# Which engine makes the low parts of 24 staged tiles of attention's result: VectorE or GpSimd

**Profiler page.** How to read it: one execution, slowest core, us unless ns; L and a number is a source line. 1 busy time by engine, 2 the same in 40 slices (tenths; PEclk the granted TensorE clock), 3 DMA queues, 4 the chain that set the end, 5 groups by cost and what they waited for, 6 DMA issues and landing times.

```text
span 1822.0 us, 29397 instructions
## 1 busy us (share of the span) xinstructions
PE 1747.6 (96%) x10380; PEld 1064.2 (58%) x10380; DVE 1209.0 (66%) x2155; ACT 1319.8 (72%) x1608; POOL 1339.0 (73%) x711
## 2 busy tenths in 40 slices
PE   7999999999999999999999999999999998999998
PEld 4555555555665455556655555556655554598887
DVE  5666666666676657766766667667666578765565
ACT  3777777776678777776677877776687867665775
POOL 2788888888677868898668778897668677642664
PEclk9999999999999999999999999999999999999999
DMA  4411111113322011133212111132222111633441
GB/s 133 154 47 42 47 42 47 41 56 102 123 82 67 26 36 47 47 105 128 76 57 66 42 47 41 56 105 62 70 69 66 33 50 59 188 117 124 147 140 36
DMA packets 142932, 137.72 MB, mean 76 GB/s; under 512 B 60740, under 2 KB 121284, under 8 KB 141764
## 3 DMA queue, kind: packets, MB, share of 16 engines
q1 hardware_dynamic: 139716, 127.38, 23.2%
q0 software_dynamic: 3072, 8.46, 1.3%
HBM read 102.70 MB, written 29.69 MB: 73 GB/s over the span
## 4 chain that ended last, share of the span: by engine, by line
PE 69%; POOL 9%; DVE 6%; issue 6%; ACT 6%; DMA 2%; SPq 1%; POOLq 0%; DVEq 0%; ACTq 0%
PE av_ps L1200 19%; PE score_ps L1184 14%; PE spare_ps L1160 8%; PE spare_ps L1144 7%; POOL prob_sum L1058 6%; PE spare_ps L441 4%; PE spare_ps L1137 4%; PE y_ps L1782 4%; PE h_ps L1753 3%; DVE max_of L1361 3%; PE spare_ps L1211 3%; ACT probs L1295 2%; DMA x<-x 1%; ACT score_ps L1303 1%; PE spare_ps L490 1%
## 5 line engine op out<-in xcount | busy, mean ns | idle before, releaser
L1058 POOL TENSOR_TENSOR prob_sum<-prob_sum,probs 128x1024 f32<-128x1024 f32 (+1 forms) x384 | 908.2, 2365 | 156.4 <-ACT probs L1295 122.8
L1361 DVE TENSOR_REDUCE max_of<-spare_ps 128x1 f32<-128x512 f32 x1024 | 656.2, 682 | 277.7 <-PE spare_ps L1160 271.6
L1295 ACT ACTIVATE probs<-score_ps 128x1024 f32<-128x1024 f32 x512 | 504.3, 1022 | 294.0 <-PE score_ps L1184 287.9
L1303 ACT ACTIVATE score_ps<-shift_all 128x1024 f32<-128x1024 f32 x510 | 509.8, 1028 | 1.0
L1200 PE MATMUL av_ps<-probs,v 128*64 128x512 f32 x2048 | 495.3, 604 | 0.5 <-ACT probs L1295 0.5
L1160 PE MATMUL spare_ps<-k_hi,q_hi 64*128 64x512 f32 x1024 | 236.5, 455 | 36.9 <-DVE max_of L1361 31.4
L1200 PEld LDWEIGHTS av_ps<-probs,v 128*64 128x64 f32 x2048 | 127.0, 136 | 232.1 <-issue 193.6
L1160 PEld LDWEIGHTS spare_ps<-k_hi,q_hi 64*128 64x128 f32 x1024 | 99.2, 184 | 256.9 <-issue 206.2
L1054 POOL TENSOR_TENSOR prob_sum<-probs 128x1024 f32<-128x1024 f32 (+1 forms) x64 | 150.4, 2350 | 128.1 <-ACT probs L1295 128.0
L1184 PE MATMUL score_ps<-q_hi,k_hi 64*128 64x512 f32 x1024 | 215.1, 413 | 7.7 <-ACT score_ps L1303 7.3
L1184 PE MATMUL score_ps<-q_hi,k_lo 64*128 64x512 f32 x1024 | 203.5, 390 | 0.0
(11 more groups left out here) (279 smaller groups left out, 2299.4 us busy)
## 6 DMA issues: line engine op xcount, KB each, us to landing
shift_all<-shifts SPq DMA_DIRECT2D x64, 512.0 KB, 3.9
o_transposed<-sums SPq DMA_DIRECT2D x64, 256.0 KB, 3.0
v<-in_L_ffn_W_dram SPq DMA_DIRECT2D x16, 1024.0 KB, 5.8
o_in<-o_transposed SPq DMA_DIRECT2D x28, 512.0 KB, 4.2
w_raw<-in_L_attn_Wq_dram SPq DMA_DIRECT2D x64, 64.0 KB, 2.4
w_raw<-in_L_attn_Wk_dram SPq DMA_DIRECT2D x64, 64.0 KB, 2.2
wv_raw<-in_L_attn_Wv_dram SPq DMA_DIRECT2D x32, 128.0 KB, 3.3
shifts<-neg_rows SPq DMA_DIRECT2D x256, 1.0 KB
```

Of the source, the lines that this page charges most:

```text
L1058: pool.tensor_tensor(out, out, probs[:, n % RING, heads], ALU.add).then_inc(prob_added, 1)
L1295: act.activation(probs[:, n % RING], score_ps[n % 2][:, :, :], ACT.Exp).then_inc(probs_ready, 1)
L1303: act.activation(score_ps[n % 2][:, :, :], shift_all[:, u % 2], ACT.Copy).then_inc(seeded, 1)
L1361: dve.tensor_reduce(max_of[:, u % 2, kh, j, hd:hd + 1], bank[:, :], AX.X, ALU.max).then_inc(pass_read, 1)
```

**Old kernel.**

| what | value |
|---|---|
| time, median of 3 runs (lowest to highest) | 1822.32 us (1821.61 to 1824.98) |
| the profiled execution's own time; its span | 1823.77 us; 1822.0 us |
| busy: TensorE, VectorE, ScalarE, GpSimd | 1747.6, 1209.0, 1319.8, 1339.0 us |
| subtractions into o_lo on VectorE, x25: shortest, median, longest | 1224, 2017, 3226 ns |
| GpSimd additions into prob_sum, 128x1024: median | 2387 ns |
| all waits of TensorE for VectorE's row maxima | 31.4 us, 76 times, longest 2.0 us |
| all waits of TensorE's column sums for GpSimd | 5.1 us, 8 times, longest 1.0 us |

**Task.**

```python
def attn(query, Wq, Wk, Wv, Wp, bp):
    q = jnp.einsum('bnd,hde->bhne', query, Wq) * scale
    k = jnp.einsum('bmd,hde->bhme', query, Wk)
    v = jnp.einsum('bmd,hde->bhme', query, Wv)
    attn = jax.nn.softmax(jnp.einsum('bhne,bhme->bhnm', q, k), axis=-1)
    out = jnp.einsum('bhnm,bhme->bnhe', attn, v)
    out = jnp.swapaxes(out, -1, -2).reshape(B, N, E * H)
    return jnp.dot(out, Wp) + bp
x = layernorm(x + attn(x, Wq, Wk, Wv, Wp, bp))
x = layernorm(x + cross(ctx, x, conv_w, conv_b))
x = layernorm(x + experts(x, Wg, W1, W2))
```

**Modification.** The low parts of the 24 tiles of batches 0 to 2 are made in GpSimd's program, at the same named place of the half, where they come behind the additions of that place. VectorE keeps those of the last batch (`LAST_TILES` is 24). The wait for the high part and the semaphore that is raised are the same.

```diff
-    def split_low(self, dve, T):
+    def split_low(self, eng, T):
         buf, _, _ = self.o_place(T)
         high, low, _ = self.split_place(T)
-        dve.wait_ge(self.o_hi_done, T + 1)
-        dve.tensor_tensor(low, buf, high.bitcast(F32), ALU.subtract).then_inc(self.o_lo_done, 1)
+        eng.wait_ge(self.o_hi_done, T + 1)
+        eng.tensor_tensor(low, buf, high.bitcast(F32), ALU.subtract).then_inc(self.o_lo_done, 1)
...
                     for name, *at in route_steps(h)[place]:
                         if name == "wp":
                             route.wp_low(pool, *at)
+                        if name == "split":
+                            route.split_low(pool, *at)
...
-                if name == "split":
+                if name == "split" and at[0] >= LAST_TILES:
                     route.split_low(dve, *at)
```

**Outcome.** New time over old: 0.9957, so close to no change.

The changed kernel takes 1814.18 us (median of 6 runs, 1813.24 to 1816.30) against 1822.12 us (6 runs, 1820.96 to 1824.98): ratio 0.9957, 95% interval 0.9946 to 0.9967.

A forecast was written before the change was run, and what follows sets the result against it. TensorE was taken to bound the kernel where the change acts, so only its waits count: 1822.3 - 5.2 (row maxima) - 0.5 (other 21) + 1.0 (ScalarE) gave 1817.6, told as 1818.0 us, range 1815.5 to 1821.8.

The forecast's parts named there:

- TensorE bounds the kernel there, and the end moves only by its waits: Halves projecting a finished batch beside the next one's attention: TensorE, in order, is busy 106 to 108 of each 110 us.
- The three waits for row maxima go nearly whole: First tiles of batches 0 to 2: TensorE's bank waits of 1.2, 2.00 and 1.99 us vanish, 5.2 us.
- Some 1.0 us comes back as waits for ScalarE: ScalarE alternates exponentials and seeds, so TensorE waits for it and some 1 us of the gain returns.
- The 21 others bring 0.5 us: Other tiles' subtractions stand behind the projection wait; VectorE is early again by its next maximum, so only 0.5 us.
- GpSimd has room: On GpSimd a unit of two halves is 28 us; additions, two low parts and weight splits make about 26.
- its sums are done some 3 us before they are asked for: GpSimd's sums are asked for some 3 us after they are done.
- The way to 1827 us: Loads of o wait for late GpSimd; Wv, additions, totals 2 us late per batch; near 1827 us; slower by over 0.2%: 0.07.
- The sum: Whole kernel: 1822.3 - 5.2 - 0.5 + 1.0, or 1817.6 us, told as 1818.

**Why the prediction was right about the place and wrong about the size.**

**The main cause.** The gain of 7.9 us comes from three instructions that held up TensorE, and from the half clock that followed two of these waits. At the first tile of each of the batches 0 to 2, VectorE made the low part (up to 3.06 us) ahead of row maxima that held PSUM banks, and TensorE, which bounds the attention, waited 1.18, 2.00 and 1.99 us for them; behind each of the two long waits it then ran 3.4 us at half its clock. With all 24 low parts left on VectorE and only these three made two passes later, the kernel took 1814.21 us, ratio 0.9955 (0.9939 to 0.9972); the change has 1814.18 us, ratio 0.9957. With the 21 others moved to GpSimd and these three left in place it took 1822.30 us, ratio 0.9999.

**TensorE bounds the kernel there, and the end moves only by its waits.** Right that TensorE bounds it: VectorE's 51 us less and GpSimd's 45 us more show nowhere by themselves. But the end moved by TensorE's clock too.

**The three waits for row maxima go nearly whole, and that is worth 5.2 us.** The waits went wholly; their price was the step that failed. The forecast took it from their length alone and put the half clock behind them at nothing. Behind each wait of 2 us TensorE ran 3.4 us at half its clock (granted clock 0.50, 1.2 in place of 2.4 GHz). In the two profiles the three places gave 1.51, 2.94 and 2.84 us, 7.3 us together. When only the 21 other tiles were moved, the wait in the second batch was still 1.98 us, but no half clock followed in the profile, and that kernel was 1.46 us ahead there: so half of the 2.94 us is the clock. The windows of the kernel before had shown it: a mean granted clock of 0.98 in the stretches with projections against 1.00 in the stretch without. The forecast used only their busy times.

**Some 1.0 us comes back as waits for ScalarE.** The size was near, the engine was not. TensorE's waits for ScalarE's seeds are 7.3 us before and 7.2 us after. What came back were two waits of TensorE's column sums for GpSimd, 0.55 us in the second batch and 0.84 us in the third, at places where the kernel before had none.

**The 21 others bring 0.5 us, since VectorE is early again behind them.** Not contradicted: moved alone they brought 0.2 us, within the noise. It missed that they matter once the first ones have moved. With the first tiles alone on GpSimd the kernel took 1817.61 us against 1822.50 us: the second tile's subtraction on VectorE made GpSimd's bias 3.35 us long in place of 2.41, and the column sums waited 1.82 and 1.85 us. With the first and second ones on GpSimd it took 1817.86 us against 1822.09 us, now with a subtraction of 3.28 us for the third tile on VectorE. Of the forms tried, only the one with all 24 moved and the one with all 24 left and three put later had the whole gain.

**GpSimd has room, and its sums are done some 3 us before they are asked for.** Right but for one unit in each of the second and third batch, where the sums came late by the 0.55 and 0.84 us named above. GpSimd was busy 98 to 99 of 110 us in the fullest stretches, and its wait for the weights of V was still 5.67 us behind the added low part. The way to 1827 us, by loads that come late behind a late GpSimd, did not open.

**The sum.** 5.2 + 0.5 - 1.0 gave 4.7 us off and was told as 4.3. From the profiles it is 7.3 us for the first tiles and 0.9 us at the seventh tiles of the first and third batch, 8.2 us, against 7.9 us in the medians. In the terms of the forecast the 7.3 us are 5.2 us of waits, less 1.4 us that came back, and 3.5 us more; of these some 3 us are the two stretches of half clock, and the rest is not traced. The two profiled executions differ by 10.5 us. Of the 2.3 us beyond 8.2 us, 1.5 us are the start and the places where only one of the two ran at half clock, 0.5 us lie behind the attention, and 0.3 us are in small steps.

**What stays open.** From which wait on the clock falls, and how often. In the eight profiled executions of these kernels the attention up to its 61st of 64 units had nine waits of TensorE of 1.8 us or more, and half clock began within or behind seven of them. A wait of 2.03 us near the end of attention stands in all eight, and half clock came with it in seven. At 1.70 and 1.71 us in one kernel, and at 1.75 to 1.78 us near the end of attention, it held. Two stretches of half clock lay where there was no wait of 1 us, only two of 0.73 and 0.65 us.

**What to carry to other kernels.**

Where one engine bounds the kernel, look for the instruction that stands ahead of what frees its buffers, before moving work to another engine: putting three subtractions two steps later on the same engine gave as much as moving 24. Price a wait of TensorE with the granted clock behind it, not by its length alone, and look where TensorE will wait next: here a wait of 2.0 us less was worth 2.9 us, as 1.5 us of clock went with it and 0.55 us came back at another engine. When work moves in part between VectorE and GpSimd, the parts that stay meet GpSimd at other moments, so a subset of a good change can be worth half of it or nothing.

**What the runs showed of the hardware.**

- A single wait of 2 us in an otherwise busy stream of matmuls can be enough for half clock: 3.4 us at 0.50 followed, at a cost of about 1.5 us. It isn't certain: the same wait (1.98 and 2.00 us) at the same place had it in one kernel's profile and not in another's. Elsewhere such a stretch cost less: that at 1023 us cost 1.35 us, and 0.5 us of it came back one unit later.
- The spread of one kernel's times goes with its clock. The kernel before took 1818.99 to 1826.02 us in 45 runs. Of the 39 whose mean granted clock is on record, the six at 0.993 or less took 1823.1 to 1826.0 us, and the eight at 0.996 or more 1819.0 to 1822.1 us. The Trainium skill ("TensorE: Matmul & The Clock Gate", "Part 1: The HAM clock gate") says that the point at which the clock rises to full speed differs from run to run of one kernel; here the share of half clock differs from run to run.
- A float32 subtraction of 128x1024 out of two SBUF tensors takes VectorE 1.22 us alone and up to 3.38 us when GpSimd works on SBUF. Among GpSimd's additions, cutting such an instruction shorter saves little: one of 128x768 took 2.76 us, one of 128x256 still 2.56 us, and one of 128x512 1.73 us.
